# Expert weights in 4608-byte rows by parity, a larger ring, row halves interleaved, the image shifted on chip

## What was changed

The expert stage now takes 8 pairs of 4+4 experts. Each weight matrix (192 x 384 or 384 x 192, contiguous in HBM) is cut into 64 rows of 4608 bytes, so that an even expert lies on partitions 0 to 63 and its odd neighbour on 64 to 127; `up` is then three steps of 64 rows and `down` six, each step with four column groups on two row halves. The rings hold 8 (w1) and 7 (w2) parts of 4 experts, and `up` of the next pair is issued ahead of `turn` and `down` of this one. `maxima` and `scores` issue heads of the two row halves alternately. In the patch stage the image's second copy, shifted by 8 columns, is made from the first one by a transfer within the chip, phi and the attention weights are loaded and turned later, and products on zeros or on the identity fill several waits.

```diff
@@ patch stage
+        def image(eng, u):
+            xb = x[u].rearrange("c (nh ph) w -> c ph nh w", ph=PATCH)
+            for c in range(C_IN):
+                rows = img[u][c * CROWS:c * CROWS + PATCH, PATCH:].rearrange("r (nh w) -> r nh w", nh=NH)
+                eng.dma_start(rows, xb[c]).then_inc(img_in[u], 16)
+        def shifted_image(eng, u):
+            eng.wait_ge(img_in[u], 16 * C_IN)
+            eng.wait_ge(padded, N_PAD)
+            for c in range(C_IN):
+                r0 = c * CROWS
+                eng.dma_start(img[u][r0 + PATCH:r0 + CROWS, PATCH:PATCH + NH * IMG - PWS],
+                              img[u][r0:r0 + PATCH, PATCH + PWS:PATCH + NH * IMG]).then_inc(img_shifted[u], 16)
...
-            sp.dma_start(phi_in[:], phi.rearrange("n p d -> (n p) d").rearrange("(t p) d -> p t d", p=P)
...
-                    for s in range(SHIFTS):
...
+            image(sp, 0)
...
+            sp.dma_start(phi_in[:], phi.rearrange("n p d -> (n p) d").rearrange("(t p) d -> p t d", p=P)
+                         ).then_inc(phi_loaded, 16)
+            image(sp, 1)
...
+            keep_clock_bf16(pe, bank[6], zeros, FILL[1])
...
+def by_parity(slots):
+    return slots.rearrange("d (k e p) -> d e k p", k=2, e=GE)
+def keep_clock_bf16(pe, bank, zeros, n):
+    for _ in range(n):
+        pe.matmul(bank[:, 0:512], zeros[:, 0:P], zeros[:], start=True, stop=True)
@@ attention
             def maxima(u, tiles):
-                for t, h0, n, keys in tiles:
-                    o = v.take()
+                for evens, odds in zip(tiles[0::2], tiles[1::2]):
+                    both = [(tile, v.take()) for tile in (evens, odds)]
...
                     for j in range(n):
-                        h = h0 + 2 * j
-                        r = STK * (h % 2)
-                        mm = pe.matmul(ov[:, j, :], qT[u][r:r + MROW, h // 2, t * P:t * P + P].bitcast(F32R),
...
+                        for (_, h0, _, _), o in both:
+                            h = h0 + 2 * j
+                            r = STK * (h % 2)
+                            mm = pe.matmul(o[:, j * keys:(j + 1) * keys],
+                                           qT[u][r:r + MROW, h // 2, t * P:t * P + P].bitcast(F32R),
...
@@ scores
+                    for j, o in enumerate(both):
+                        r = STK * j
+                        pe.matmul(o[:, 0:LE], kT[u][r:r + STK, pr, 0:P].bitcast(F32R),
+                                  qT[u][r:r + STK, pr, 0:LE].bitcast(F32R), start=False, stop=True, skip_group_check=True)
...
@@ rings and loads
-RING_W = 7
-RING_B = 3
-SELS = 4
-LAG = 6
+PAIR_E = 2 * GE
+NPAIR = N_EXP // PAIR_E
+DT = 3
+HT2 = 6
+WROW = D * HID // DB
+HALVES = 2 * NPAIR
+RING1, RING2 = 8, 7
+SELS = 6
+YS = 4
...
+        self.w1, self.w2 = (x.rearrange("n a b -> (n a b)").rearrange("(j e r f) -> j r e f", e=2, r=P, f=WROW)
+                            for x in (w1, w2))
...
-def load_w1(eng, w, q):
-    n = GE * group(q)
-    eng.dma_start(w.w1a[q % RING_W], w.w1[n:n + GE, 0:P, :].rearrange("n p k -> p n k")
...
+def load_w1(eng, w, j):
+    eng.dma_start(w.w1s[j % RING1], w.w1[j]).then_inc(w.w1_in[j % RING1], 16)
+def load_w2(eng, w, j):
+    eng.dma_start(w.w2s[j % RING2], w.w2[j]).then_inc(w.w2_in[j % RING2], 16)
@@ experts
+            def up(i, ts):
...
+                for t in ts:
+                    for e in range(GE):
+                        w = weights.w1s[(2 * i + e // 2) % RING1]
+                        for k in range(2):
+                            r = slice(DB * k, DB * k + DB)
+                            mm = pe.matmul(hbank[k][EC * e:EC * e + EC, 0:HID], xsT[r, t, GE * i + e, 0:EC],
+                                           w[r, e % 2, HID * t:HID * t + HID], start=False, stop=(t == DT - 1),
+                                           skip_group_check=True)
...
+            def down(i):
...
+                for t in range(HT2):
                     for e in range(GE):
...
+                        w = weights.w2s[(2 * i + e // 2) % RING2]
+                        for k in range(2):
+                            r = slice(DB * k, DB * k + DB)
+                            mm = pe.matmul(ybank[k][EC * e:EC * e + EC, 0:D], hT[r, t, EC * e:EC * e + EC],
+                                           w[r, e % 2, D * t:D * t + D], start=False, stop=(t == HT2 - 1),
+                                           skip_group_check=True)
...
+            up(0, (0, 1, 2))
+            for i in range(NPAIR):
+                if i + 1 < NPAIR:
+                    up(i + 1, (0, 1))
+                if i >= 1:
+                    by_batch(i - 1)
+                if i + 1 < NPAIR:
+                    up(i + 1, (2,))
+                turn(i, 0)
+                if i >= 1:
+                    combine(i - 1, (0,))
+                turn(i, 1)
+                if i >= 1:
+                    combine(i - 1, (1, 2))
+                down(i)
```

More of the change, by code:

```diff
@@ L183, in patch_phase @@
         img_in = [a.sem(f"img_in{u}") for u in range(B)]
+        img_shifted = [a.sem(f"img_shifted{u}") for u in range(B)]
         emb_mm = a.sem("emb_mm")
@@ L248, in _ @@
             act.copy(attn["identr"][:].bitcast(F32R), ident[:]).then_inc(attn_ready, 1)
+            for u in range(B):
+                shifted_image(act, u)
+            wa, wb = attn["wa"], attn["wb"]
+            scale = float(HD) ** -0.5
             act.wait_ge(phi_mm, ST)
@@ L272, in _ @@
                 act.mul(wb[0:DB, j, :], bank[4 + j][0:DB, D:2 * D], by).then_inc(attn_ready, 1)
+            act.wait_ge(attn_loaded, 16 * N_ATTN)
+            act.copy(attn["mask"][:], maskf[:]).then_inc(attn_ready, 1)
+            act.mul(wb[DB:DB + 1, 0, :], wb[DB:DB + 1, 0, :], scale).then_inc(attn_ready, 1)
         @block.tensor
@@ L292, in _ @@
                           start=True, stop=True).then_inc(fsel_done, 1)
[L293 to L297, removed]
+            keep_clock_bf16(pe, bank[7], zeros, FILL[0])
             pe.wait_ge(dft_in, 16)
@@ L328, in _ @@
                 if u == 0:
[L329 to L335, removed]
+                    pe.wait_ge(phi_loaded, 16)
+                    for t in range(ST):
+                        c = slice((t % 4) * P, (t % 4) * P + P)
+                        pe.transpose(by_parity(bank[4 + t // 4][:, c]), phi_in[:, t, 0:P], ident[:])
+                        pe.transpose(by_parity(bank[6 + t // 4][0:DB, c]), phi_in[:, t, P:D], ident[:]).then_inc(phi_mm, 1)
+            pe.wait_ge(emb_ready, 2)
+            keep_clock_bf16(pe, bank[0], zeros, FILL[2])
+            pe.wait_ge(w_loaded, 16 * N_W)
+            pe.wait_ge(phi_copied, 4)
+            for j in range(4):
+                o = bank[4 + j]
+                pe.transpose(o[:, 0:P], w_in[:, j, 0, 0:P], ident[:])
+                pe.transpose(o[:, P:D], w_in[0:DB, j, 1, 0:P], ident[0:DB, 0:DB])
+                pe.transpose(o[0:DB, D:D + P], w_in[:, j, 0, P:D], ident[:])
+                pe.transpose(o[0:DB, D + P:2 * D], w_in[0:DB, j, 1, P:D], ident[0:DB, 0:DB]).then_inc(wT_mm, 1)
+            keep_clock_bf16(pe, bank[0], zeros, FILL[3])
         @block.vector
@@ L404, in _ @@
                     normalize(u)
+                    dve.wait_ge(phi_squared, 4)
+                    for k, r in enumerate((P, DB)):
+                        dve.tensor_reduce(pn[0:r, k, :], sq[0:r, k, :].rearrange("d (n p) -> d p n", n=N_EXP),
+                                          AX.X, ALU.add).then_inc(pn_ready, 1)
+                    dve.wait_ge(pn_ready, 2)
+                    for k, r in enumerate((P, DB)):
+                        dve.tensor_scalar(pn[0:r, k, :], pn[0:r, k, :], PHI_EPS, None, ALU.add).then_inc(phi_summed, 1)
+def by_parity(slots):
[3 more added lines that the diff above has]
+        pe.matmul(bank[:, 0:512], zeros[:, 0:P], zeros[:], start=True, stop=True)
 class Count:
@@ L597, in values, with keep_warm, stack_T @@
                 mm.then_inc(s_filled, 1)
-            def stack_T(u, first, p):
+            def keep_warm(o, n):
+                for _ in range(n):
+                    pe.matmul(o[:, 0:D], ident[:], wa[:, 0, :], start=True, stop=True)
+            def stack_T(u, first, p, warm=0, sources=()):
                 o = s.take()
                 pe.wait_ge(s_freed, s.free())
+                keep_warm(o, warm)
+                for sem, n in sources:
+                    pe.wait_ge(sem, n)
                 for t in range(QT):
@@ L648, in scores @@
                     pe.wait_ge(s_freed, s.read(at["q2"]))
[L649 to L656, removed]
+                pairs = (g * GROUP // 2, g * GROUP // 2 + 1)
+                for pr in pairs:
+                    both = [s.take() for j in range(2)]
+                    pe.wait_ge(s_freed, s.free())
+                    for o in both:
                         pe.matmul(o[:, 0:P], identb[:], mask[:, 1, :], start=True, stop=True, skip_group_check=True)
@@ new lines, in scores @@
+                    for j, o in enumerate(both):
```

(180 more changed lines are left out.)

367 lines of the change are left out of this document (129 added, 238 removed).

## What the kernel has to compute

```python
h = tok(x)                    # 16x16 patches, real part of rfft2, weighted, @ proj_w.T + proj_b, class row, positions
h = concatenate([h, txt], 1)  # 325 tokens of 192
h = h + attn(layernorm(h))    # 12 heads of 16, rotary, causal softmax, Wq Wk Wv Wo
h = h + ffn(layernorm(h))

def ffn(x):                                   # n = 64 experts, p = 16 slots each, d = 192, h = 384
    logits = einsum('bmd,npd->bmnp', x, phi / norm(phi))
    Dw = softmax(logits, axis=1); Cw = softmax(logits.reshape(b, m, n * p), -1)
    Xs = einsum('bmd,bmnp->bnpd', x, Dw)
    hdn = layernorm(Xs) * ln_g + ln_b         # per expert
    hdn = gelu(einsum('bnpd,ndh->bnph', hdn, w1) + b1)
    Ys = einsum('bnph,nhd->bnpd', hdn, w2) + b2
    return einsum('bsd,bms->bmd', Ys.reshape(b, n * p, d), Cw)
```

## Where the time went without the edit

| | |
|---|---|
| time, median of 3 runs | 383.37 us (379.68 to 386.93) |
| the profiled execution's own time | 378.46 us |
| its span (slowest core; the cores take 362.1 to 376.7 us) | 376.7 us |
| busy: PE, PEld, DVE, ACT, POOL | 323.0, 222.1, 134.8, 107.0, 46.3 us |
| HBM read | 43.12 MB |
| granted clock of the slowest core, mean | 0.755 |

### Profiler output for the unedited kernel

One profiled execution on the slowest core, in us unless ns is written; L12 is line 12 of the kernel. 1 busy time (PEld: TensorE's weight loads), 2 busy tenths in 40 slices (PEclk: granted clock), 3 DMA queues, 4 the chain that ended last, 5 costly groups with the idle time before them and its releaser, 6 DMA issues. The chain is left out here.

```text
span 376.7 us, 6000 instructions; the slowest of 8 cores (362.1 to 376.7 us)
## 1 busy us (share of the span) xinstructions
PE 323.0 (86%) x2050; PEld 222.1 (59%) x2050; DVE 134.8 (36%) x351; ACT 107.0 (28%) x226; POOL 46.3 (12%) x91
## 2 busy tenths in 40 slices
PE   8669966999999999799984999798799986739992
PEld 3548834766766667566553549797545454316582
DVE  5262148443441374410258214756312100101113
ACT  1222032420243460354124425643032211201120
POOL 2000075000000004000004000012412211201000
PEclk9688675555565795556697558999899989968997
DMA  5980020000000000000008999964079999999401
GB/s 137 194 175 12 1 57 0 0 2 0 1 0 2 2 1 0 2 0 2 0 1 194 340 239 302 295 210 140 0 203 271 241 350 256 300 300 221 169 2 53
DMA packets 29121, 44.01 MB, mean 117 GB/s; under 512 B 1774, under 2 KB 20828, under 8 KB 29092
## 3 DMA queue, kind: packets, MB, share of 16 engines
q1 hardware_dynamic: 26604, 42.12, 42.8%
q10 hardware_dynamic: 2488, 1.51, 1.6%
HBM read 43.12 MB, written 0.50 MB: 116 GB/s over the span
## 5 line engine op out<-in xcount | busy, mean ns | idle before, releaser
L971 DVE TENSOR_REDUCE at_mx<-at_vbank 128x1 f32<-128x326 f32 (+2 forms) x44 | 24.5, 561 | 24.0 <-PE at_vbank L633 24.0
L1798 DVE COPY ex_hT<-ex_tbank 128x384 f32<-128x384 f32 x16 | 8.9, 558 | 67.3 <-PE ex_tbank L1718 67.3
L633 PE MATMUL at_vbank<-at_kT,at_qT 48*128 48x326 f32 (+2 forms) x72 | 28.3, 468 | 0.0
L1708 PE MATMUL ex_hbank<-wt_w1b,xsTb 64*32 64x384 f32 x128 | 14.2, 516 | 13.4 <-DMA wt_w1b<-in_L_ffn_w_dram 13.4
L633 PEld LDWEIGHTS at_vbank<-at_kT,at_qT 48*128 48x128 f32 x72 | 16.4, 271 | 6.9 <-issue 5.7
L604 PE MATMUL at_sbank<-attn_identr,attn_stk 128*128 128x128 f32 x108 | 15.8, 315 | 5.4 <-DVE attn_stk L946 3.7
L326 PE MATMUL pt_bank<-pt_weff,pt_img 96*128 96x192 f32 (+1 forms) x64 | 16.5, 437 | 3.5 <-DVE pt_posb L376 3.5
L840 ACT CAST at_qT<-at_sbank 128x384 fp32r<-128x384 f32 x24 | 10.5, 482 | 31.0 <-PE at_sbank L604 31.0
L1783 ACT COPY ex_ys<-ex_pbank 64x192 f32<-64x192 f32 x32 | 10.1, 314 | 31.6 <-PE ex_pbank L1741 31.2
L604 PEld LDWEIGHTS at_sbank<-attn_identr,attn_stk 128*128 128x128 f32 x108 | 13.4, 171 | 8.6 <-issue 8.5
L326 PEld LDWEIGHTS pt_bank<-pt_weff,pt_img 96*128 96x128 f32 (+1 forms) x64 | 15.4, 265 | 4.4 <-issue 3.8
(11 more groups left out here) (282 smaller groups left out, 632.1 us busy)
## 6 DMA issues: line engine op xcount, KB each, us to landing
wt_w<-in_L_ffn_w_dram SPq DMA_DIRECT2D x10, 1152.0 KB, 17.6
wt_w1a<-in_L_ffn_w_dram SPq DMA_DIRECT2D x10, 768.0 KB, 16.1
wt_w1b<-in_L_ffn_w_dram SPq DMA_DIRECT2D x16, 384.0 KB, 15.2
after_phi<-in_L_ffn_w_dram SPq DMA_DIRECT2D x2, 1152.0 KB, 19.2
all_lg<-in_L_ffn_w_dram SPq DMA_DIRECT2D x2, 1152.0 KB, 13.6
lg<-in_L_ffn_w_dram SPq DMA_DIRECT2D x2, 1152.0 KB, 13.3
after_phi<-in_L_ffn_w_dram SPq DMA_DIRECT2D x2, 768.0 KB, 16.5
e1T<-in_L_ffn_w_dram SPq DMA_DIRECT2D x2, 768.0 KB, 12.7
```

Of the source, the lines that this page charges most:

```text
L633: mm = pe.matmul(ov[:, j, :], qT[u][r:r + MROW, h // 2, t * P:t * P + P].bitcast(F32R), kT[u][r:r + MROW, h // 2, 0:keys].bitcast(F32R), s ...
L971: dve.tensor_reduce(mx[u][:, t, h0:h0 + 2 * n - 1:2], o[:, 0:n * keys].rearrange("p (n k) -> p n k", n=n), AX.X, ALU.max).then_inc(v_freed, 1)
L1708: mm = pe.matmul(o[EC * e:EC * e + EC, 0:HID], xsTb[r:r + DB, n % HALF + e, 0:EC], weights.w1b[i % RING_B][r:r + DB, e, :], start=False, s ...
```

## A guess before measuring

TensorE, at a low clock, was taken to bound attention and the weight stream the expert stage. The sum was 383.4 - 21 - 10 - 16 - 4 = 332 us, 8 times in 10 between 308 and 358.

## On the chip

Run time went down by 13.2%.

| | before | after |
|---|---|---|
| time, median of 10 runs | 381.35 us (378.5 to 386.93) | 332.56 us (328.94 to 335.79) |
| the profiled execution's own time | 378.46 us | 333.96 us |
| its span | 376.7 us | 332.3 us |
| mean granted clock of the slowest core | 0.755 | 0.879 |

The ratio of after to before is 0.8681, 95% interval 0.8629 to 0.8734: the change takes 13% off. This ratio, like those of the experiments, compares only executions in which neither die of the chip ran slower than usual, and so it is not quite the ratio of the medians in the table (0.872).

What follows compares the result with a forecast made beforehand.

Steps and rivals of the forecast that it cites:

- 31 us off attention: Attention: 21 us from overlapping products on the two row halves plus 10 us from a higher clock.
- 16 off the experts: Expert stage: faster weight stream, larger ring and no idle TensorE, less the cost of more down products; net 16 us.
- 4 off the patch stage: Patch stage: the changed order of image and phi saves about 4 us.
- 21 us from the maxima and the largest score products: Attention: if row halves overlap, 41.9 us of these products falls to about half, a gain of 21 us.
- The 10 us for the clock: Attention: a denser array and idle products may lift the clock from 0.54 towards 1.00, counted as 10 us.
- The idle products, forecast to help attention: Attention: idle products, with a denser array, may lift the clock of 0.54; 10 us counted for both.
- the 13.4 us of waiting for weights: Expert stage: faster streaming and a larger ring remove 13.4 us of idle TensorE, within the net 16 us.
- Larger packets, forecast to raise the rate to 340 GB/s: Expert stage's weight stream: packets of 4608 bytes should raise 300 GB/s to some 340.
- The doubled number of down products: Expert stage: down products double in number, each at half the rows; a cost within the net 16 us.
- The strongest rival: Row halves do not overlap: attention keeps its time, expert products take some 30 us more, about 395 us; slower: 0.04.

## Afterwards

### Why the prediction was right, and where it was not

The time was forecast at 332 us and came out at 332.56 us. That closeness is partly luck. The forecast took 31 us off attention, 16 off the experts and 4 off the patch stage; by the medians of the cores attention lost 37.5 us and the experts 5.8, the patch stage grew by 5.4, and the dispatch, for which the sum had no term, lost 6.4. These errors largely cancelled. The time that the forecast started from, 383.4 us, was also 2 us above the median of ten runs.

**The main cause is the overlap of products on the two row halves of the array, which attention's new order of issue allows.** TensorE bounded attention, at a clock near the 1.2 GHz level, and its maxima and score products use 48 or 64 of the 128 rows. Issuing heads of the two row halves alternately lets two of them run at once. The maxima products (attention's first set, for the row maxima) kept their 468 ns each and went from 28.3 to 14.2 us of busy time when only this was changed, and half of them then start within 10 ns of another, where none did. In the whole change maxima and scores together take 28 us less of TensorE's time on core 7 (28.3 to 13.8 and 22.9 to 9.4 us). Alone on the kernel before the new order gave 32.7 us (379.81 to 347.08 us), and undone in the changed kernel it cost 37.6 us (370.12 against 332.56 us). The Trainium skill, TensorE: Matmul & The Clock Gate, Part 3 (Packing small matmuls), says that products on different tiles of the array can run concurrently in it. The trace agrees, with 14.2 against 28.3 us.

**Attention, forecast -31 us, measured -37.5 us (median of the cores).** The mechanism was right. The forecast expected 21 us from the maxima and the largest score products, and with the new order alone these two groups fell by 21.8 us (28.3 to 14.2 and 13.6 to 5.9 us). It left out the smaller score products (13.9 us of busy time before on core 7, 5.9 after). The 10 us for the clock were put down to a denser array and to the idle products (products on zeros or the identity, issued to keep TensorE busy in a wait). The rise that paid came with the new order alone: the clock went from 0.63 to 0.77 (medians of the cores), and the 402 products that the order does not touch took 61.5 in place of 72.3 us. The idle products raise it further, and give no time: without them attention takes 111.1 us at a clock of 0.74, with them 111.5 us at 0.83.

**The idle products, forecast to help attention, help the dispatch instead.** The sum had no term for the dispatch. The dispatch became 6.4 us shorter, and without the added idle products it takes 67.7 and not 60.0 us: the clock of its first 30 us lies at 0.50 to 0.83 without them, and at 0.95 to 1.00 with them. They are worth some 8 us of the kernel's time (340.60 us without them, 332.56 with them).

**The experts, forecast -16 us, measured -5.8 us: the term that was over-sized most.** The rate of the weight stream did rise, on the slowest cores from about 300 to between 326 and 337 GB/s (the forecast said 340, without a working), and the 13.4 us of waiting for weights did go. But TensorE's idle time in the stage hardly changed: 20.5 us of 109.4 before on the slowest core, 20.1 of 103.8 after. In place of the waits for weights it now stops three or four times in the midst of its products, for 6 to 9 us a core together, and on every core the clock falls to 0.50 for 3.4 or 6.8 us within 2 us of the end of the longest stop. With the later 20 MB of weights not loaded (the rings filled once and used again), the stops vanish on all cores, the stage takes 90.6 us, and the kernel 319.83 us; so some 11 us are still held back by the stream. That the stops are waits for program code, moved by the same DMA engines, fits three things: the traces mark 16 KB packets as "instruction", one of them starts within each of the three stops of core 7, and the expert stage now has 1416 products where it had 872. It was not shown directly. The Trainium skill, Runtime: NRT & Kernel Launch, Instruction fetch mechanics, says that an engine's instruction memory is refilled in blocks of 16 KiB, which agrees with the size of those packets.

**Larger packets, forecast to raise the rate to 340 GB/s, did part of it and saved no time.** With every packet cut from 4608 to 1536 bytes the rate was 311 in place of 327 GB/s in the same stretch (medians of the cores), and the expert stage kept its length (101.8 against 102.0 us). The kernel before, with 1.78 KB a packet, ran at 289 GB/s (medians of the cores, from 300 to 340 us). So more than half of the rise, from 289 to 311, comes from something else, which stays open; all transfers of weights now fill 128 partitions, while half of the old w1 transfers filled 64, but this was not tried. The Trainium skill, HBM Reference, Specifications (TRN2), gives about 358 GB/s as a core's share when both cores of a pair stream. The 326 to 337 GB/s over 25 us on core 7 lie below it; single slices of 8.3 us on that core lie above it, up to 398 GB/s.

**The doubled number of down products cost nothing.** The forecast counted it as a cost. But the 96 instructions on half the rows take 2.11 us for 8 experts at the full clock, as 48 on all rows did (twice 1.11 us): the two row halves run at once on top of the four column groups. The up products fell from 3.12 to 2.10 us for 8 experts, since 192 rows are three steps of 64 on both halves for 8 experts, where they were a step of 128 rows and one of 64 for each 4.

**The patch stage, forecast -4 us, measured +5.4 us: the wrong sign.** On the slowest cores the first image's products start when they did (27.1 against 27.3 us), and the second's end when they did (46.7 against 47.0 us), because TensorE waits 4.3 us for the second image's copy made on chip (1.7 to 5.1 us on seven of the cores, none on core 5):

```profile
39.32 7.39 PE L337 MATMUL pt_bank<-pt_weff,pt_img 96*128 96x192 f32 x32 [4.26 <-DMA pt_img<-pt_img]
```

The turning of the attention weights, which filled a gap between the images before, now stands behind them, and so do eight idle products of 3.5 us. Taking the added idle products out gave 1.3 us back; the rest is put down to the new order. Whether the old order of this stage would be better in the new kernel was not tried.

**The strongest rival** (row halves do not overlap, attention keeps its time, 395 us) is refuted by the halved busy time, by the pairs of products that start together, and by both runs on the order of issue (32.7 us gained with it alone, 37.6 us lost without it).

### What to carry to other kernels

Where products use at most half the rows, look at the order of issue before the amount of work: two neighbours on different halves cost as much as one, and it shows in the profile as a group's busy time that falls while the mean of one product stays. When a stream stops being waited for, look at what else shares its path and at the clock behind the longest stops; a stage's idle time can stay the same while its releaser changes. And measure idle products stage by stage, in time and not in clock: here they were worth 8 us in the dispatch and nothing in attention, although they raised the clock in both.

### What the runs showed of the hardware that was not expected

- The granted clock can lie near its lower level while TensorE's busy time is complete: 0.54 over 45 us with 45.00 us busy in attention before. Interleaving the halves, with nothing else, raised the stage from 0.63 to 0.75, although TensorE then was busy for 97.5 of 114.9 us and not 137 of 149.
- A run of products without a wait between them stopped for up to 4.5 us in the same groups of products on all 8 cores while weights streamed at over 300 GB/s, and did not stop with the stream gone.
- The overlap of row halves comes on top of that of column groups: 96 instructions of 64 rows and 32 columns took 2.11 us, where 48 of 128 rows and 32 columns took 2.22 us.
